# Patch stage of a vision-transformer kernel: the first tile's products begin in front of the rate product, the weight transposes and the first rows in front of the small matrices, the biases behind the queries

### Which function is being tuned?

```python
y = _layernorm(patches, ln1_w, ln1_b)                      # 768 numbers a patch
y = jnp.einsum('bnp,pd->bnd', y, lin_w) + lin_b            # to 256
y = _layernorm(y, ln2_w, ln2_b)
y = jnp.concatenate([cls, y], axis=1) + pos_embedding
h = h + _L0_attn_ref(_layernorm(h), Wq, bq, Wkv, bkv, Wo, bo)
```

### What does the change do?

On PE, the first four products of tile 0 are issued in front of the rate product, its other two behind it. Behind the embedding PE first turns the attention weights and the rows of tiles 0 and 1, then makes the query biases and the small matrices "wl" and "wn", then the throw-away products and the other rows. The four products of "bl" move behind the query products. DVE adds the constant row after two of its four chunks, writes `xn` for tiles 3 and 4 (POOL for 0 to 2), and makes what hangs on "bl" behind the queries. ACT's copies and roots follow the new order. The number of fills stays the same.

```diff
     f.append((("rt",), "rates"))
     f.extend((("y", t), "dve") for t in range(TT))
+    f.extend((("wT", n), "act") for n in ("q0", "o0"))
+    f.append((("wkvT",), "act"))
+    f.append((("xT", 0, 0), "act"))
+    f.append((("bq",), "act"))
     f.append((("wl",), "dve"))
     f.append((("wn",), "dve"))
-    f.append((("bl",), "dve"))
...
+    f.extend((("xT", 0, i), "act") for i in (1, 2))
     f.append((("k0",), "dve"))
     for g in range(6):
         f.append((("q0", g), "act" if g % 2 else "dve"))
+    f.append((("bl",), "dve"))
...
-            for t in range(TT - 1):
+            for t in range(TT - 2):
                 pool.wait_ge(rstd_ready, ROOT["placed", t])
...
+            for of, t in ROOTS[1:-3]:
+                root_of(of, t)
             attn_weight("q0")
+            root_of("embedded", TT - 1)
             attn_weight("o0")
...
-            inverse_root(P, slice(TT - 1, TT))
+            root_of("placed", TT - 2)
+            turned(0, js=(0,))
+            b = take(act, ("bq",))
+            empty(act.copy(bqh[:, :], b[:, 0:2 * NH]))
+            root_of("placed", TT - 1)
             act.wait_ge(cols_in, 16 * N_COLS)
-            turned(0)
+            turned(0, js=(1, 2))
...
-                for k in range(POOL_CHUNKS[0]):
+                for k in range(2):
                     centred_weights(k)
                 dve.wait_ge(norm_rows_in, 32)
                 b = take(dve, ("cr",))
                 empty(dve.tensor_tensor(c_row, b[:, 0:D], r_lin, ALU.add))
+                for k in range(2, POOL_CHUNKS[0]):
+                    centred_weights(k)
...
+            dve.wait_ge(xn_by_pool, TT - 2)
+            for t in (TT - 2, TT - 1):
+                dve.wait_ge(rstd_ready, ROOT["placed", t])
+                dve.tensor_scalar(xn[:, t, :], h[:, t, :], mv[:, t, 0:1], rstd[:, t:t + 1],
+                                  ALU.subtract, ALU.mult).then_inc(xn_ready, 1 if t == TT - 1 else TT - 1)
...
+            opened(("y", 0))
+            embedding(0, range(4))
+            b = fill(("rt",))
...
+            for t in range(TT):
+                fill(("y", t))
+                full(embedding(t, range(4 if t == 0 else 0, PK)))
             pe.wait_ge(attn_w_in, 16 * N_ATTN_W)
...
-            turn(0, 1, awake=2)
+            turn(0, 1, js=(0,))
+            query_bias()
+            small_matrices()
+            turn(0, 1, awake=2, js=(1, 2))
...
+            small_biases()
             emptied(pe, ("k0",))
```

More of the change, by code:

```diff
@@ L756, in composed_weights, with root_of @@
                 empty(act.mul(composed[n].rearrange("p k o -> p (k o)"), b[:, :], KSCALE))
-            for of, t in ROOTS[1:-1]:
+            def root_of(of, t):
                 inverse_root(LAST if (of, t) == ("embedded", TT - 1) else P, slice(t, t + 1))
-            b = take(act, ("bq",))
-            empty(act.copy(bqh[:, :], b[:, 0:2 * NH]))
+            for of, t in ROOTS[1:-3]:
+                root_of(of, t)
             attn_weight("q0")
+            root_of("embedded", TT - 1)
             attn_weight("o0")
@@ L1150, in small_matrices, with small_biases @@
                                         head_of[:, :].unsqueeze(2).to_broadcast([P, NH, HD]), ALU.mult))
+            def small_biases():
                 b = take(dve, ("bl",))
                 empty(dve.tensor_copy(bl[:, :], b[:, 0:4]))
+                emptied(dve, ("bl",))
+                dve.tensor_copy(biases[:, 0:2], c_bv1)
+                dve.tensor_copy(biases[:, 2:4], bl[:, 2:4])
+                dve.tensor_scalar(biases[:, 4:6], c_bq1, KSCALE, None, ALU.mult).then_inc(q_bias_ready, 1)
             def embedded(t):
@@ L1733, in _, with opened @@
             at_fill = [0]
+            def opened(key):
+                emptied(pe, FILLS[FILL[key] - 8][0])
+                return bank_of(key)
             def fill(key):
@@ L1813, in small_matrices, with small_biases, query_bias, embedding @@
                 full(product(b[:, 0:P], [(ci, w8[2])]))
+            def small_biases():
+                ci = rep_i.rearrange("p h d -> p (h d)")
+                cc_ = rep_c.rearrange("p h d -> p (h d)")
                 b = fill(("bl",))
-                for m, (n, c_) in enumerate((*mats, (1, ci))):
+                for m, (n, c_) in enumerate(((0, cc_), (1, cc_), (2, ci), (1, ci))):
                     ins = product(b[:, m:m + 1], [(c_, blr[:, n:n + 1])])
                 full(ins)
+            def query_bias():
                 b = fill(("bq",))
+                pe.wait_ge(wl8_ready, 1)
                 full(product(b[:, 0:2 * NH], [(bq8.rearrange("p n d -> p (n d)"), ident[0:2 * NH, 0:2 * NH])]))
[L1821 to L1828, removed]
+            def embedding(t, ks):
+                b = bank_of(("y", t))
                 rows = P if t < TT - 1 else LAST
-                for k in range(PK):
+                for k in ks:
                     if t == 0:
@@ L1838, in _ @@
                     ins = pe.matmul(b[0:rows, 0:D], patT[:, k, t * P:t * P + rows], lin_w[:, k, :], start=(k == 0), stop=(k == PK - 1))
-                full(ins)
-            small_matrices()
+                return ins
+            opened(("y", 0))
+            embedding(0, range(4))
+            b = fill(("rt",))
+            pe.wait_ge(image_of_ready, 1)
+            pe.wait_ge(rstd_ready, 1)
+            for t in range(TT):
+                ins = product(b[:, t * NG:(t + 1) * NG], [(image_of[:, t * P:(t + 1) * P], rstd[0:96, 0:NG])])
+            full(ins)
+            for t in range(TT):
+                fill(("y", t))
+                full(embedding(t, range(4 if t == 0 else 0, PK)))
             pe.wait_ge(attn_w_in, 16 * N_ATTN_W)
@@ L1871, in composed_weights, with turn @@
                 full(ins)
-            def turn(n, ready, awake=0):
-                for j in range(3):
+            def turn(n, ready, awake=0, js=range(3)):
+                for j in js:
                     b = fill(("xT", n, j))
-                    if j == 0:
+                    if j == js[0]:
                         keep_awake(b, awake)
                     for t in range(2 * j, min(2 * j + 2, TT)):
-                        if n == 0 and t < TT - 1:
+                        if n == 0 and t < TT - 2:
                             pe.wait_ge(xn_by_pool, t + 1)
```

12 lines of the change are left out of this document (removed).

### What did one profiled run look like?

The page is one execution under the profiler, slowest core; times in us unless marked ns, Lnnn a source line. Parts: engine busy times, 40 slices in busy tenths (PEclk is TensorE's granted clock), DMA queues, the critical chain, the costliest instruction groups (busy, mean ns, idle before and its releaser), DMA issues.

```text
span 290.4 us, 5610 instructions
## 1 busy us (share of the span) xinstructions
PE 254.6 (88%) x2199; PEld 208.9 (72%) x2199; DVE 201.9 (70%) x483; ACT 101.1 (35%) x243; POOL 58.4 (20%) x117
## 2 busy tenths in 40 slices
PE   5999989896999999999999799988788999745696
PEld 4888879795986677877777587866566776434584
DVE  2884866487532697888979667856878548987831
ACT  2571352115325511111112564672304337444000
POOL 8770540054012000000000144992000000000000
PEclk9988979757899999999999999999899999969599
DMA  7949540000005300000000000000000000000011
GB/s 202 270 129 282 154 166 5 2 2 2 2 2 180 146 2 0 0 0 2 0 1 0 2 0 2 3 0 2 2 3 0 0 0 2 0 0 1 0 36 47
DMA packets 14471, 12.01 MB, mean 41 GB/s; under 512 B 2995, under 2 KB 13902, under 8 KB 14446
## 3 DMA queue, kind: packets, MB, share of 16 engines
q1 hardware_dynamic: 14376, 11.62, 13.5%
q10 hardware_dynamic: 70, 0.05, 0.1%
HBM read 11.05 MB, written 0.61 MB: 40 GB/s over the span
## 4 chain that ended last, share of the span: by engine, by line
PE 70%; DVE 18%; ACT 7%; issue 3%; POOL 1%; ACTq 0%; DVEq 0%; POOLq 0%
PE bank L1756 46%; PE bank L1838 5%; PE bank L2250 5%; PE bank L1911 3%; PE bank L1944 3%; DVE part L1600 2%; PE bank L1975 2%; PE bank L1751 2%; DVE big L1664 1%; DVE keys_n L1645 1%; PE bank L1886 1%; DVE big L1698 1%; ACT big L1002 1%; PE bank L1783 1%; ACT xT L776 1%
## 5 line engine op out<-in xcount | busy, mean ns | idle before, releaser
L1756 PE MATMUL bank<-xT,big 128*128 128x296 f32 (+1 forms) x192 | 45.7, 391 | 0.0
L1756 PEld LDWEIGHTS bank<-xT,big 128*128 128x128 f32 x192 | 34.3, 190 | 9.5 <-issue 0.2
L1756 PE MATMUL bank<-xT,fT 128*128 128x296 f32 (+12 forms) x96 | 24.6, 416 | 0.6 <-DVE xT L1621 0.6
L853 ACT ACTIVATE cen<-bank 128x296 f32<-128x296 f32 x20 | 8.3, 418 | 46.4 <-PE bank L1756 40.7
L1756 PE MATMUL bank<-big,cur 128*128 128x256 f32 (+1 forms) x100 | 23.3, 381 | 0.7 <-DVE cur L1375 0.7
L1751 PE MATMUL bank<-ident,ones 128*128 128x128 f32 x104 | 18.0, 340 | 5.3 <-POOL rsd L559 3.5
L1756 PEld LDWEIGHTS bank<-xT,fT 128*128 128x128 f32 x96 | 17.2, 191 | 7.1 <-issue 2.1
L1756 PEld LDWEIGHTS bank<-big,cur 128*128 128x128 f32 (+1 forms) x100 | 18.0, 182 | 4.9 <-DVE cur L1375 1.5
L1751 PEld LDWEIGHTS bank<-ident,ones 128*128 128x128 f32 x104 | 16.8, 249 | 5.8 <-POOL rsd L559 3.5
L1388 DVE SCALAR_TENSOR_TENSOR h<-bank,route,h 128x256 f32<-128x256 f32 (+1 forms) x40 | 17.0, 478 | 2.9 <-PE bank L1756 2.9
L669 POOL TENSOR_SCALAR big<-keys_n,k_w 128x256 f32<-128x256 f32 x24 | 17.5, 748 | 4.8 <-DVE keys_n L1479 4.8
(11 more groups left out here) (325 smaller groups left out, 514.9 us busy)
## 6 DMA issues: line engine op xcount, KB each, us to landing
big<-in_x SPq DMA_DIRECT2D x3, 576.0 KB, 7.6
big<-in_L_ffn_w_gate SPq DMA_DIRECT2D x2, 512.0 KB, 6.8
big<-in_L_ffn_w_up SPq DMA_DIRECT2D x2, 512.0 KB, 6.8
big<-in_L_ffn_w_down SPq DMA_DIRECT2D x1, 1024.0 KB, 5.5
small<-in_L_tok_lin_w SPq DMA_DIRECT2D x3, 256.0 KB, 5.4
small<-in_L_ffn_w_gate SPq DMA_DIRECT2D x1, 768.0 KB, 4.6
small<-in_L_ffn_w_up SPq DMA_DIRECT2D x1, 768.0 KB, 6.9
small<-in_L_ffn_w_down SPq DMA_DIRECT2D x1, 768.0 KB, 8.2
```

Of the source, the lines that this page charges most:

```text
L853: empty(act.activation(silu[:, c, :], b[:, 0:HP], ACT.Silu))
L1756: ins = pe.matmul(out_, a_, b_, start=(n == 0), stop=(n == len(pairs) - 1))
```

### What were the times without the change?

| | |
|---|---|
| median of 3 runs | 292.12 us (292.08 to 292.67) |
| profiled execution | 292.1 us, of which 290.4 us from the first to the last instruction |
| PE busy | 254.6 us, 88% |
| DVE, ACT, POOL busy | 70%, 35%, 20% |
| mean granted clock of PE | 0.929 of full speed |

### What was expected?

The prediction took the chain, on PE for 70% of the 290.4 us span, with half-clock stretches and an 8.15 us handoff, as the bound. Forecast: 292.1 - 1.7 - 1.9 + 0.9 = 289.4 us, range 287.9 to 291.3.

### Did it help?

Change in run time: -0.83%.

| | before | changed |
|---|---|---|
| median of 13 runs each, same chip | 292.67 us (291.95 to 294.8) | 291.08 us (288.99 to 292.92) |
| profiled execution, its span | 292.1, 290.4 us | 290.77, 289.0 us |
| mean granted clock of PE in it | 0.929 | 0.929 |

The ratio is 0.9917, with an interval of 0.989 to 0.9943: faster, by 2.4 us. On the 292.12 us of the kernel before that is 289.7 us; forecast were 289.4. The means (290.68 to 293.04) give 0.992 as well; the medians alone would give 0.995, since the runs of the changed kernel lie in two groups, five from 289.0 to 289.6 and eight from 290.8 to 292.9. In the ratios of the experiments executions more than 1.5% above a kernel's fastest are left out; where that matters, the mean of all stands beside it, but for one run of 340.53 us of the kernel before.

What follows compares the result with a forecast made beforehand.

Steps and rivals of the forecast that it cites:

- The first tile (-1.7): Rate product and embedding: dense passes ahead of the rate product keep full clock, gaining 1.7 us, bounds 0 and 1.8.
- I take it that the clock stays at 1.00 here: In the embedding: with eight dense passes replacing the thin rate product, PE's clock does not fall; worth 1.7 us.
- The handoff (-1.9): From DVE's first work on tile 4 to the first query product: 6.2 to 6.3 us instead of 8.12, gaining 1.9.
- the banks' new neighbours: In the reordered fills: changed bank neighbours cost nothing, since their emptiers are all done earlier.
- The half clock behind it (+0.9): Behind the embedding: one 3.4 us half-clock stretch, about 37.2 to 40.6, costs 0.9 us; bounds 0 and +1.7.
- the second rival: Behind the embedding: two half-clock stretches, 37.2 to 44.0, leave 1.0 us gained, 291.1 us; chance 0.20.
- the two terms of the clock: Embedding and query products: 1.7 us gained by full clock in the first, 0.9 lost to half clock behind it.
- The biases (0): Ahead of the scores: the eight "bl" passes fit PE's 1.1 us wait, cost 0; 0.95 without that cover.
- The rule on transposes: Behind the embedding: the Trainium skill's claim that transposes don't count as busy PE for the clock; would give 291.1 us.

Runs made afterwards that it cites:

- the handoff alone: The changed kernel with the rate product again ahead of all of the embedding and the constant row behind four chunks: 290.7 us, ratio 0.985.
- the faster versions: The changed kernel with five throw-away products, rate product first (288.76 us); with five and two, whole change (288.75 us); five and two, rate product first (289.03 us).
- the first tile alone: The kernel before with only tile 0's first four products ahead of the rate product and the constant row behind two chunks: 294.04 us, ratio 1.0007.

### Why the sum came out, and by which steps

**The first tile (-1.7).** In the stage right: PE began as soon as two chunks and the row were there, found no wait inside tile 0, and the embedding ran at 1.00. In the sum wrong. The step that failed is "I take it that the clock stays at 1.00 here" as a cause worth 1.7 us: it took the fall at 20.10 for a cost of the order. Of the three other profiles with the rate product ahead of the embedding, in the handoff alone and in two of the faster versions, none shows that fall; their last embedding pass ends at 31.7 to 32.5 us, and at 31.3 to 32.6 in the eight profiles with the new order. How often the kernel before has the fall is not known, since it was profiled once. And where an edit did keep the embedding at full clock, alone or by throw-away products, the ratio was 1.0007 and 0.9991. The intervals leave a gain of at most 0.7 and 1.3 us. The 0.73 us earlier start is no part of it for certain: 0.40 of it is DVE beginning at 16.18 instead of 16.58, and the profiled executions of these kernels begin PE's stage anywhere from 16.9 to 18.4.

**The handoff (-1.9).** Right, at 8.12 to 6.48, and 6.23 where the clock held, inside the forecast 6.2 to 6.3. DVE of the changed kernel in order of time, to be held against the earlier trace rows:

```profile
35.97 0.18 DVE L1208 BATCH_NORM_AGGREGATE mv<-st 128x2 f32<-128x6 f32 x1
36.08 0.41 DVE L1230 TENSOR_SCALAR xn<-h,mv,rstd 128x256 f32<-128x256 f32 x1
36.75 0.41 DVE L1230 TENSOR_SCALAR xn<-h,mv,rstd 128x256 f32<-128x256 f32 x1 [0.26 <-ACT rstd L720]
```

ACT of the changed kernel in order of time, to be held against the earlier trace rows:

```profile
36.18 0.29 ACT L719 ACTIVATE var<-mv,eps_c 128x1 f32<-128x1 f32 x1
36.51 0.20 ACT L720 ACTIVATE rstd<-var 128x1 f32<-128x1 f32 x1
37.33 1.11 ACT L778 COPY xT<-bank 128x256 f32<-128x256 f32 x4 [0.62 <-PE bank L1921]
```

Counted from 32.05: the last variance at +4.10 (forecast +4.1), ACT's last root at +4.66 (+4.8), `xn` of tile 4 at +5.11 (+5.35). ACT's root now begins 0.03 us behind the variance; before, the weight copies held it back for 0.48. DVE writes tile 3 in the gap while ACT takes the root. From the end of that `xn` to the first query product it is 1.37 us instead of 2.43. The chain of the kernel before shows one reason that the forecast did not name:

```profile
39.78 0.41 DVE xn L1214
40.19 0.61 DVE wlT L1145
40.84 0.67 PE bank L1886 x4
```

The rows of tiles 2 and 3 went into the bank of "wl" (eight fills earlier), which DVE emptied only behind `xn` of tile 4, so PE waited for that copy. Its idle time there was only 0.18 us, since it turned tiles 0 and 1 at half clock until then; at full clock, in the first tile alone, it was 1.71 us. In the new order these rows wait for the bank of ("y", 4), which DVE had read by 32.53 us. The prediction put the banks' new neighbours at nothing. On the chain the 1.64 us of the handoff divide into 0.58 up to the end of `xn` of tile 4, 0.51 from there to PE's next rows (0.65 to 0.14), and 0.55 in ACT's copies, fewer of which are left behind the last rows; PE's passes between take 0.68 in both (four at full clock before, two at half clock now). No run changed ACT's order or the banks alone. Then the half clock costs its part: PE's last four blocks end at 37.98, +5.9 instead of +5.8, and the copies at +6.4. This gain does not hang on where the clock falls: 6.49 in the handoff alone, 6.23 to 6.28 in the five versions with more for PE to do in its wait. It is what lasts of the change.

**The half clock behind it (+0.9).** The mechanism was right and the size was not, in the profiled execution: half clock came in the handoff, at 36.4 instead of 37.2, but lasted 6.8 us. The query products lost (43.2 - 38.53) / 2 = 2.3 by the clock, 2.22 by the stage, instead of 0.65. This is the second rival, priced at 291.1; the profiled execution has 290.8.

**The sum.** Measured are 2.4 us (1.7 to 3.2 by the interval). Less the handoff's 1.6 to 1.9 that leaves 0.5 to 0.8, and by the interval perhaps nothing, for all the rest, the two terms of the clock among it. The forecast gave those 0.8 together, as 1.7 less 0.9. The handoff alone, without the first tile's part, gains as much as the whole change (0.992 by the means of all executions). So the time came out near by luck: of the two terms of the clock the gain did not last and the loss was larger in the profile, and their forecast difference was small.

**The biases (0).** Right: 1.11 us before the scores became 1.15.

**The rule on transposes.** It spoke for the second rival and that rival's stretch came, but not by that rule: six transposes put in the same place kept the clock at 1.00. The clock held there with six passes of 128 columns more, of either kind, and not with eight of one column.

**Open.** Why the six added passes kept the clock there and the eight of "bl" did not; each version has one profile. Whether the first tile's part gives anything together with the throw-away products (0.9868 with it, 0.983 without, in overlapping intervals), and what decides where the later half-clock stretches fall: the kernel before has them from 54.2, 71.3, 207.8, 255.6 and 269.3 us, the version with six transposes from 50.7, 88.3, 163.4, 255.5 and 269.2.

### What carries over to other kernels?

A half-clock stretch in one profile can be a cost of that execution, not of the place where it stands: before pricing its removal, profile the kernel a few times, and count on the waits that you shorten, which stayed gone in the profiles here (a handoff of 6.2 to 7.3 us in every version of the new one, 8.1 to 8.6 in the old). When a reorder thins PE's work ahead of a dense stage, try a few throw-away passes in a wait that PE has anyway: six more of 128 columns kept the clock for the query products in all five versions that had them. An engine's list in which long copies stand between a variance and its root is worth reordering, since what waits there is the whole chain. When you move fills, look up which bank each of them waits for: here the last rows stood behind a copy that had nothing to do with them.

### What was not expected of the hardware?

Executions of one kernel on one chip spread by more than the change is worth: 23 runs of the kernel before took 290.2 to 295.5 us. The time that PE spent at half clock (from mean clock and span, as above) was 37.5 to 51.2 us in them, but it hardly goes with the time: the run of 295.46 us had 41.1 us, one of 291.96 had 51.1, and over the 23 the correlation is 0.22. In other versions it goes with the time more: the correlation is 0.68 over the 13 runs of the changed kernel and 0.77 over the 12 without throw-away products ahead of the last rows. Where a stretch lies, on the chain or in a wait, may count beside how long all of them are; where the spread comes from was not shown.

The Trainium skill, page "TensorE: Matmul & The Clock Gate", section "What's actually happening", says that the number of slow products at a kernel's start varies from run to run. The profiles here show such a variation between versions in the middle of the program too: with the rate product in front and nothing added there, the embedding was at half clock for 3.4 us in one profile and at full clock in three.
